# Where the centring product and the copy of the turned sums stand in a software-pipelined deformable convolution

## The diff under test

In ScalarE's stream `copy_turned` goes from behind the fourth y hat of a tile to ahead of the third, and `square` from behind the sixth to behind the ninth (behind `copy_acc`). In TensorE's stream `center` goes from behind the projections of steps 8 and 9 of the even tile to behind that tile's last projections and `project_gathered`. The loads stay in their order.

```diff
                 for s in range(NS):
+                    if s == 2 and not first:
+                        copy_turned(t - 1, pair == 0)
                     y_step(t, u, s, first)
-                    if s == 3 and not first:
-                        copy_turned(t - 1, pair == 0)
                     if s == 4 and u == 0 and pair == 2:
                         gate_log(i - 2)
                     if s == 6 and u == 0 and pair == 2:
                         gate_value(i - 2)
-                    if s == 5 and u == 1 and pair:
-                        square(i - 1)
                     if s == 7 and not first:
                         if u == 1 and pair:
                             eng.wait_ge(cen_done, i)
                         copy_acc(t - 1, 1 - u)
+                    if s == 8 and u == 1 and pair:
+                        square(i - 1)
                     if s == 8 and not last:
                         x_distances(t + 1, 1 - u, i + 1 + u)
...
                     if lo + BLK == 4 and u == 1 and pair:
                         variance(i - 1)
-                    if lo + BLK == 10 and u == 0 and pair:
-                        center(i - 1, t + 1)
                 project_gathered(t, u)
+                if u == 0 and pair:
+                    center(i - 1, t + 1)
```

## The computation

```python
def bilinear_gather(img, ys, xs):       # four corners of every sampling point
    ...
def deform_conv(x, offset, w, b):
    ...                                  # 9 taps, points moved by the offsets
    sampled = bilinear_gather(x, ys, xs)
    out = jnp.einsum('bckhw,ock->bohw', sampled, w.reshape(w.shape[0], C, K))
    return out + b[None, :, None, None]
...
dc = deform_conv(dsc, offset, dc_w, dc_b)
nhwc = dc.transpose(0, 2, 3, 1)
m = nhwc.mean(-1, keepdims=True)
v = nhwc.var(-1, keepdims=True)
ln = (nhwc - m) * jax.lax.rsqrt(v + EPS) * ln_g + ln_b
attn = jax.nn.sigmoid(ln.transpose(0, 3, 1, 2))
return dsc * attn                        # added to x
```

## Baseline

| what | value |
|---|---|
| median of 3 runs | 957.93 us (957.85 to 960.85) |
| the profiled execution, its own time | 960.6 us |
| its span in the profile | 958.8 us |
| PE busy | 789.6 us (82%) |
| DVE busy | 720.8 us (75%) |
| ACT busy | 571.2 us (60%) |
| POOL busy | 412.4 us (43%) |
| 600:635 us: PE, DVE, ACT busy of 35.00 | 32.43, 31.45, 29.68 |
| granted clock in 600:635 us | 1.00 |
| one pair of tiles: line 641 at 638.77 us, second next at 674.26 us | 35.49 us |

### Its profile

How to read it: one execution, slowest core, us unless ns; L and a number is a source line. 1 busy time by engine, 2 the same in 40 slices (tenths; PEclk the granted TensorE clock), 3 DMA queues, 4 the chain that set the end, 5 groups by cost and what they waited for, 6 DMA issues and landing times.

```text
span 958.8 us, 24472 instructions
## 1 busy us (share of the span) xinstructions
PE 789.6 (82%) x9542; PEld 480.3 (50%) x9542; DVE 720.8 (75%) x998; ACT 571.2 (60%) x757; POOL 412.4 (43%) x452
## 2 busy tenths in 40 slices
PE   3989789433869970989998999999989899899986
PEld 3533458313329960545555555555555555555453
DVE  4697743204856782898898898898898889889886
ACT  3202143100333342788788788788888888889874
POOL 6200001000010007576766767766676676676630
PEclk9998897857899995999999999999999999999998
DMA  5000040124003469386876877868867868778650
GB/s 224 13 0 1 0 89 23 20 70 44 1 0 105 125 173 300 94 248 181 225 226 184 228 218 202 235 199 206 249 188 211 240 190 211 228 204 224 206 156 13
DMA packets 96882, 142.70 MB, mean 149 GB/s; under 512 B 42672, under 2 KB 80912, under 8 KB 92256
## 3 DMA queue, kind: packets, MB, share of 16 engines
q1 hardware_dynamic: 84096, 114.43, 42.7%
q0 software_dynamic: 12448, 25.35, 10.4%
q10 hardware_dynamic: 288, 2.21, 0.6%
HBM read 108.90 MB, written 14.68 MB: 129 GB/s over the span
## 4 chain that ended last, share of the span: by engine, by line
PE 45%; DMA 17%; DVE 13%; SPq 12%; ACT 6%; issue 6%; ACTq 0%; DVEq 0%
PE PS L1029 42%; DMA regW<-positions 11%; DVE X L764 4%; ACT regL L650 3%; DVE regH L919 2%; SPq L351 2%; SPq L354 2%; SPq L371 2%; DVE regW L967 1%; SPq L372 1%; PE PS L1152 1%; DMA X<-in_x 1%; DVE X L767 1%; DVE stats L768 1%; SPq L341 1%
## 5 line engine op out<-in xcount | busy, mean ns | idle before, releaser
L465 POOL DMA_INDIRECT regW<-patch_table,regW x384 | 376.3, 980 | 132.5 <-issue 107.3
L1029 PE MATMUL PS<-regL 64*128 64x384 f32 x1152 | 227.3, 509 | 17.7 <-DMA regW<-taps 17.2
L650 ACT ACTIVATE regL<-regW,spc 128x768 f32<-128x768 f32 x192 | 172.5, 925 | 67.5 <-DMA regW<-positions 31.6
L967 DVE SCALAR_TENSOR_TENSOR regL<-regL,PS 128x768 f32<-128x768 f32 x192 | 178.4, 951 | 45.2 <-PE PS L1029 40.2
L967 DVE SCALAR_TENSOR_TENSOR regW<-regW,PS 128x768 f32<-128x768 f32 x192 | 179.8, 950 | 33.1 <-PE PS L1029 31.6
L650 ACT ACTIVATE regW<-regW,spc 128x768 f32<-128x768 f32 x192 | 169.6, 924 | 39.1 <-PE PS L1029 24.8
L1029 PEld LDWEIGHTS PS<-regL 64*128 64x128 f32 x1152 | 101.1, 187 | 90.3 <-issue 25.1
L1029 PE MATMUL PS<-regL,regW 64*128 64x384 f32 x384 | 87.9, 535 | 34.9 <-DVE regL L967 21.1
L1029 PE MATMUL PS<-PAD,taps 128*128 128x512 f32 x224 | 104.5, 625 | 13.3 <-ACT PAD L516 12.6
L1029 PE MATMUL PS<-regL,spc 128*32 128x128 f32 x2560 | 110.4, 277 | 0.2 <-DVE regL L967 0.2
L1029 PEld LDWEIGHTS PS<-regL,spc 128*32 128x32 f32 x2560 | 80.4, 109 | 52.2 <-issue 48.5
(11 more groups left out here) (120 smaller groups left out, 816.3 us busy)
## 6 DMA issues: line engine op xcount, KB each, us to landing
regW<-positions SPq DMA_DIRECT2D x32, 1536.0 KB, 7.3
regL<-positions SPq DMA_DIRECT2D x64, 288.0 KB
patch_table<-regL SPq DMA_DIRECT2D x35, 256.0 KB, 3.0
regW<-patch_table,regW POOLq DMA_INDIRECT x384
regL<-positions SPq DMA_DIRECT2D x64, 96.0 KB
regW<-taps SPq DMA_DIRECT2D x64, 88.0 KB
regL<-taps SPq DMA_DIRECT2D x32, 160.0 KB
regL<-taps SPq DMA_DIRECT2D x32, 144.0 KB
```

The lines of the kernel that those rows point to most:

```text
L465: eng.indirect_dma_start(G[:, u, q * 128:(q + 1) * 128], None, table_d, bass.IndirectOffsetOnAxis(ap=slot[:, u, q:q + 1], axis=0)).then_in ...
L650: eng.activation(hat_of(u, s), ys_of(u, s), ACT.Relu, bias=dn("row", s % WJ, s % WJ + 1)).then_inc(e_ready, 1)
L967: eng.scalar_tensor_tensor(out=e, in0=e, scalar=1.0, in1=PS[:, 2 * v:2 * v + 2, 0:GN], op0=ALU.min, op1=ALU.mult).then_inc(z_ready, 1)
L1029: return eng.matmul(out, lhsT, rhs, start=start, stop=stop)
```

## Measured

Run time went down by 1.0%.

| | before | after |
|---|---|---|
| median | 960.85 us (957.85 to 962.18, 5 runs) | 950.17 us (947.94 to 952.43, 5 runs) |
| ratio, 95% interval | | 0.9898 (0.9871 to 0.9924) |
| the profiled execution, its span | 960.6 us, 958.8 us | 952.43 us, 950.6 us |
| PE, DVE, ACT busy | 789.6, 720.8, 571.2 us | 790.6, 721.7, 570.4 us |
| hats of steps 4 to 7 of the first tile start at; from there to the end of the span | 387.70 us, 571.1 us | 390.19 us, 560.4 us |

The kernel is 1.0% faster, 10.7 us by the medians. The engines do the same work as before; only waiting went away. The two traces differ by 2.5 us in stages that the change doesn't touch (387.70 against 390.19 us at hats of the first tile), so their spans differ by 8.2 us only; from there to the end the difference is 10.7 us.

The account below looks back on a forecast made before the run. The prediction took no engine as full in the loop over pairs, VectorE nearest. Fifteen pairs at 0.85 us of removed wait gave 13 us, so 945 us, with 936 to 954 in 8 of 10 cases.

Parts of the forecast that it names:

- TensorE's wait at the centring product: Even tile passing into odd: the centring product on TensorE stands 0.83 us for the turned sums' copy, late behind four hats.
- VectorE is the engine nearest to full: Loop over pairs: no engine is full, VectorE is nearest with its steps, sums and weighings.
- the row products of the odd tile come 1.96 us earlier: Odd tile, steps 1 and 2: row products start about 0.83 + 1.13 = 1.96 us earlier.
- the centring work is not saved: Odd tile, step 3: centring now stands ahead of this row product and takes back about 1.1 us.
- some 0.85 us per pair: VectorE at step 3: the gain that remains is the removed wait, over fifteen pairs 15 x 0.85 = 13 us.
- the accumulator copy of the odd tile would come earlier, not later: ScalarE, odd tile: this copy waits for the centring product, was already late before, and was expected a little earlier.
- The feared end: Tile border: late centring signal holds ScalarE's accumulator copy and later hats; half a microsecond per pair, about 965 us.
- the odd-to-even side and the squaring change nothing: Odd to even: nothing waited for the copy, so moving it changes nothing; `square` moves into slack, its product two steps later.
- The thought that loads could hold up the even tile's hats: Even tile: loads follow a tile's last row product by a fixed time; if they hold up hats, less is gained.

## Review

### Why the prediction was right, and which term was too large

The prediction was 945 us with a range of 936 to 954, 13 us gained; 950.17 us was measured, 10.7 us gained. Of the 5.2 us between 945 and 950.17, the gain accounts for 2.3; the other 2.9 are the base, since the forecast started from the 957.93 us of three runs and the median of five is 960.85.

The main cause of the gain is a wait taken away. In the kernel before TensorE stood before the centring product until ScalarE had copied the turned sums, which it did only behind four hats whose positions had landed late: 9.3 us over the 15 pairs. After the change no such wait is left. Each half of the change removes it alone: with only the copy moved ahead of the third hat the kernel took 950.82 us, with only the centring product moved behind the even tile's last projections (and the squaring that reads it moved along) 950.87 us, against 960.87 us. With the copy put two hats later, behind the sixth, and the product in its old place it took 1002.94 us; with the copy behind the sixth hat and the product in its new place 956.01 us.

Point by point:

- That TensorE's wait at the centring product ends with a late copy behind late positions was right. Matmuls behind a waiting one do not pass it: the row products for steps 1 and 2 had all their inputs by 646.6 us and started at 649.09 us. The Trainium skill, "TensorE: Matmul & The Clock Gate", section "Step-by-step: what each phase is for", says that matmuls stay in program order and only weight loads are pulled ahead; the trace agrees for the matmuls.
- That VectorE is the engine nearest to full was wrong, by the same trace: from 600 to 635 us TensorE was busy for 32.43 us and VectorE for 31.45. The sum does not depend on it, because it was taken from TensorE's wait.
- That the row products of the odd tile come 1.96 us earlier was right for the pair that was read: they started 2.96 us behind the start of the projections of steps 8 and 9 before (649.09 - 646.13) and 0.99 us after (645.23 - 644.24), and VectorE's idle time at step 1 fell from 2.63 to 0.67 us.
- That the centring work is not saved and takes about 1.1 us back at step 3 was right: idle there rose from 0.27 to 1.28 us, by 1.01. The run with the copy alone shows that the product's place is worth nothing by itself.
- The term that was mis-sized is "some 0.85 us per pair" times fifteen. It came from one pair, whose wait was 0.83 us. Over all 15 pairs the wait was 0.20 to 1.93 us, with a mean of 0.62 and a median of 0.43. A pair at 857 us shows what a usual one gives: from the projections of steps 8 and 9 to the odd tile's next row products took 862.91 - 857.39 = 5.52 us before and 856.99 - 851.97 = 5.02 us after, 0.50 us, of which 0.43 is the wait. The averages say the same: the centring products follow each other every 35.31 us before and 34.62 after, 0.69 us less, and the mean wait is 0.62. So 9.3 us of waits and 15 x 0.07 = 1 us around them make 10.3 us, and 10.7 was measured, not 13. The pair at 857 us, TensorE in the kernel before and in the kernel after:

```profile
857.39 1.07 PE L1029 MATMUL PS<-regW,spc 128*32 128x128 f32 x24
...
862.91 1.56 PE L1029 MATMUL PS<-regL 64*128 64x384 f32 x8
```

```profile
851.97 1.07 PE L1029 MATMUL PS<-regW,spc 128*32 128x128 f32 x24
...
856.99 1.56 PE L1029 MATMUL PS<-regL 64*128 64x384 f32 x8
```

- That the accumulator copy of the odd tile would come earlier, not later, was right: it started 6.81 us behind the start of the projections of steps 8 and 9 before (652.94 - 646.13) and 5.35 us after (649.59 - 644.24). The feared end, in which the product at the tile's border holds ScalarE up, did not come: ScalarE waits 0.18 us for it in ten of the pairs, and no pair is longer for that: the starts of the centring products are 34.60 to 34.66 us apart throughout.
- That the odd-to-even side and the squaring change nothing was right: VectorE's wait there is 0.67 us in both kernels, and the squaring (652.44 us) ends before its reader starts (653.82 us).
- The thought that loads could hold up the even tile's hats held in part: ScalarE waits 0.26 us for positions there (659.14 us), and every pair still takes 34.6 us.

Not separated: where the 0.07 us per pair beside the wait comes from.

### What to carry to other kernels

A wait that repeats in a loop is not of one size. Before it is multiplied by the count, list it for every round: here one pair read alone (0.83 us) was a third above the mean (0.62 us). When an instruction in an in-order stream waits for a late producer, the wait can be cured at either end, and here the two cures did not add; but moving the consumer behind work that is ready also bought room for later disturbances: with it, a copy two hats later (behind the sixth and not the fourth) cost 5.1 us (956.01 against 950.87) and not 42. Once the wait was gone, the product's place only changed which step behind it was late, and not by how much in sum: VectorE waited 1.73 + 0.27 = 2.00 us with the product in its old place and 0.67 + 1.28 = 1.95 us with it in the new one.

### What was not expected of the hardware

TensorE's granted clock fell after some waits of 1.89 to 3.59 us, and not after others of like length. With the copy two hats later, the stretch from 818.80 to 823.00 us ran at 0.59 of full speed, so for most of it at the lower of the two levels (1.2 of 2.4 GHz); TensorE had stood 2.06 us just before, and 1.36 us some 7 us earlier. That earlier gap of 1.27 to 1.37 us stands in all 15 pairs, with a slow product behind the wait or not. In 9 of the 15 pairs the product behind such a wait was slow; of four waits of 1.92 us two had a product of 1.13 us behind them and the others one of 1.59 and one of 1.92 us, and behind waits of 2.15, 2.29, 2.39 and 2.40 us it took 1.13 us too. So the length of the wait alone does not decide, and what does is not shown. Of the waits in the kernel before, the longest two (1.65 and 1.93 us) had a product of 1.13 and 1.10 us behind them. The lost clock cost nearly as much (20.0 us of busy time) as the longer waits themselves (24.7 us). The Trainium skill, "TensorE: Matmul & The Clock Gate", section "A second HAM failure mode: psum-queue depth-cycling", tells of a kernel whose short pauses between groups of matmuls made the clock swing between its two levels, so that its throughput fell. The trace agrees: the pauses here are short too, and the lower clock, 0.59 in the 4.2 us behind the one of 2.06 us, cost time on top of them.
